# Scores from stacked keys and queries: pairs of heads over 128 rows, laid out through DRAM

## The edit

Keys and queries of two heads are stacked: rows 0 to 31 hold the high keys of a pair (two heads of 16 rows), 32 to 63 the low keys, 64 to 95 the high keys again, 96 to 127 ones; against them stand high queries, high queries, low queries, and minus the maximum. The queries of a pair hold a zero for the other head. One product of 200 columns then gives the scores of two heads, so a unit has four products of 200 columns. A head's scores for the maximum come from the first 96 rows, 361 columns as before, now with the low parts. The rows are brought to their places by way of DRAM: one write of the queries, one of the keys, and three reads of each. GpSimd makes the pairs (`q_pairs`) in place of the blocks. Splitting on ScalarE and VectorE goes over 128 rows at once. The first two chunks of the token stage (`lead_...`) both come after the last batch.

```diff
+        qd = pair("q_of_pairs", [128, 2, KH, 2, LQ], BF16)
+        k2 = pair("k_hi_and_lo", [128, 2, KH, LK], BF16)
+        q_rows = [nc.dram_tensor(f"q_of_pairs_rows{s}", (128, 2 * KH * 2 * LQ), BF16, kind="Internal").ap() ...]
+        k_rows = [nc.dram_tensor(f"k_rows{s}", (128, 2 * KH * LK), BF16, kind="Internal").ap() ...]
+        kt = several(3, "k_stacked", [128, HP, LK], BF16)
+        qt = several(3, "q_stacked", [128, HP, 2, LQ], BF16)
...
+                def keep_q(b):
+                    s = b % 2
+                    sp.wait_ge(qd_done, 2 * b + 2)
+                    sp.dma_start(q_rows[s], qd[s][...]).then_inc(q_kept[s], 16)
+                def keep_k(b):
+                    s = b % 2
+                    wait_emptied(sp, "K1", b)
+                    sp.dma_start(k_rows[s], k2[s][...]).then_inc(k_kept[s], 16)
+                def stack_q(b):
+                    s, w = b % 2, b % 3
+                    sp.wait_ge(q_kept[s], 16 * (b // 2 + 1))
+                    if b > 2:
+                        sp.wait_ge(scores_done, 6 * (b - 2))
+                    src = q_rows[s].rearrange("(g p) (l c) -> l p g c", g=4, l=2)
+                    for c in range(2):
+                        sp.dma_start(qt[w][32 * c:32 * c + 32, ...], src[0]).then_inc(qt_loaded[w], 16)
+                    sp.dma_start(qt[w][64:96, ...], src[1]).then_inc(qt_loaded[w], 16)
+                def stack_k(b):
+                    s, w = b % 2, b % 3
+                    sp.wait_ge(k_kept[s], 16 * (b // 2 + 1))
+                    src = k_rows[s].rearrange("(g p) (l c) -> l p g c", g=4, l=2)
+                    for c in range(3):
+                        sp.dma_start(kt[w][32 * c:32 * c + 32, ...], src[c % 2]).then_inc(kt_loaded[w], 16)
+                for t in range(-2, B):
+                    if has(t + 4):
+                        sp.wait_ge(norm_done, t + 3)
+                        load_ctx(sp, ins, m, t + 4, t % 2)
+                    if has(t + 2):
+                        keep_q(t + 2)
+                        keep_k(t + 2)
+                        stack_q(t + 2)
+                        stack_k(t + 2)
+                    if t % 2 == 0 and has(t):
+                        zero_rows(t // 2)
...
-                def q_blocks_high(b): ...
-                def q_blocks_low(b): ...
+                def q_pairs(b):
+                    s = b % 2
+                    wait_emptied(pool, "Q", b)
+                    if b > 1:
+                        pool.wait_ge(q_kept[s], 16 * (b // 2))
+                    for l, src in enumerate((qh, ql)):
+                        nc.gpsimd.tensor_tensor(
+                            qd[s][:, l, :, :, :], src[:, :, :].unsqueeze(2).to_broadcast([128, KH, 2, LQ]),
+                            m.first_or_second[:, :]..., ALU.mult).then_inc(qd_done, 1)
...
                 def scores_for_max(b, h, clips):
                     if h == 0:
-                        pe.wait_ge(qb_done, 2 * b + (2 if clips else 1))
+                        pe.wait_ge(qt_loaded[b % 3], copies(b // 3 + 1))
+                        pe.wait_ge(kt_loaded[b % 3], copies(b // 3 + 1))
...
-                    nc.tensor.matmul(bank, qbh[b % 3][:, k, j, :], keys, start=not clips, stop=True
-                                     ).then_inc(max_filled[h % 2], 1)
+                    nc.tensor.matmul(mring[i][0:LQ, 0:LK], qt[b % 3][ALL, 2 * g + k, i, :], kt[b % 3][ALL, 2 * g + k, :],
+                                     start=True, stop=True).then_inc(max_filled[i], 1)
...
                     if not clips:
-                        for c in range(2):
-                            high(c)
-                            last = low(c, slice(0, 128))
+                        for g in range(4):
+                            last = product(g, slice(0, 128), True, True)
```

More of the change, by code:

```diff
@@ L16 @@
 HG = H // 4
+HP = H // 2
 KT = 3
@@ L87, in setup @@
         inside = sb("inside_bound", [1, 1])
-        half = sb("half_rows", [128, 4])
+        quarter = sb("quarter_rows", [128, HH])
         np_ = ctx.enter_context(nc.psum_tensor("row_norm_psum", [128, 512], F32))
@@ L144, in _ @@
             nc.vector.tensor_copy(m.ident_b[:, :], m.ident[:, :])
-            nc.vector.tensor_copy(m.headmask_b[:, :], m.headmask[:, :])
-            for c in range(2):
-                nc.vector.tensor_tensor(m.pairmask_b[:, 4 * c:4 * c + 4], m.headmask[:, 0:4], m.headmask[:, 4:8],
-                                        ALU.add)
-            nc.vector.reduce_sum(half[:, :], m.ident[:, :].rearrange("p (o i) -> p i o", o=2)[:, 0:4, :], axis=X
+            nc.vector.reduce_sum(m.first_or_second[:, :], m.headmask[:, :].rearrange("p (g i) -> p i g", i=2),
+                                 axis=X)
+            nc.vector.reduce_sum(quarter[:, :], m.ident[:, :].rearrange("p (o i) -> p i o", o=4)[:, 0:HH, :], axis=X
                                  ).then_inc(zeroed, 1)
             dve.wait_ge(zeroed, 2)
-            nc.vector.tensor_copy(m.half_b[:, :], half[:, :])
+            nc.vector.tensor_copy(m.quarter_b[:, :], quarter[:, :])
             nc.vector.tensor_copy(m.expert_f[:, :], m.expert_u[:, :])
@@ L326, in attention @@
         cT = sb("ctx_over_std_T", [128, KH, LK])
-        qd = sb("q_hi_twice", [128, KH, 2, LQ], BF16)
+        qh = sb("q_hi", [128, KH, LQ], BF16)
         ql = sb("q_lo", [128, KH, LQ], BF16)
-        ks = several(3, "k_hi_and_lo", [128, HG, LK], BF16)
-        k1 = several(3, "k_hi_and_ones", [128, HG, LK], BF16)
+        qd = pair("q_of_pairs", [128, 2, KH, 2, LQ], BF16)
+        k2 = pair("k_hi_and_lo", [128, 2, KH, LK], BF16)
+        q_rows = [nc.dram_tensor(f"q_of_pairs_rows{s}", (128, 2 * KH * 2 * LQ), BF16, kind="Internal").ap()
+                  for s in range(2)]
+        k_rows = [nc.dram_tensor(f"k_rows{s}", (128, 2 * KH * LK), BF16, kind="Internal").ap() for s in range(2)]
+        kt = several(3, "k_stacked", [128, HP, LK], BF16)
+        qt = several(3, "q_stacked", [128, HP, 2, LQ], BF16)
         v = several(3, "v", [128, KT, H, 2 * DH])
-        qbh = several(3, "q_block_hi", [128, KH, HH, LQ], BF16)
-        qbl = several(3, "q_block_lo", [128, KH, HH, LQ], BF16)
         mx = pair("score_max", [LQ, H])
@@ L380, in attention @@
         mneg_cleared = sem("minus_max_spread_cleared")
-        k1_ones = sem("k_ones_set")
-        k1_copied = [sem(f"k_hi_copied{s}") for s in range(3)]
         mrow_done = sem("minus_max_rows_done")
+        qt_cleared, kt_ones = sem("q_stacked_cleared"), sem("k_stacked_ones_set")
+        q_kept = [sem(f"q_rows_written{s}") for s in range(2)]
+        k_kept = [sem(f"k_rows_written{s}") for s in range(2)]
+        qt_loaded = [sem(f"q_stacked{s}") for s in range(3)]
+        kt_loaded = [sem(f"k_stacked{s}") for s in range(3)]
         raw_done = sem("raw_scores_done")
@@ L422, in score_banks, with slots, copies @@
             return mbanks if b == B - 1 and u % 2 else scores
-        def own(c):
-            return slice(64 * c, 64 * c + 64)
+        HIGH, ALL, MAX = slice(0, 64), slice(0, 96), slice(96, 128)
+        def slots(k):
+            return slice(k, HP, 2)
+        def copies(n):
+            return 16 * 3 * n
         def either(eng, program):
@@ L451, in _ @@
[L451 to L457, removed]
+                def keep_q(b):
+                    s = b % 2
+                    sp.wait_ge(qd_done, 2 * b + 2)
+                    sp.dma_start(q_rows[s], qd[s][:, :, :, :, :].rearrange("p l k i q -> p (l k i q)")
+                                 ).then_inc(q_kept[s], 16)
@@ new lines, in stack_k @@
+                def stack_k(b):
[3 more added lines that the diff above has]
+                    for c in range(3):
+                        sp.dma_start(kt[w][32 * c:32 * c + 32, :, :].rearrange("p (g k) t -> p g (k t)", k=KH),
+                                     src[c % 2]).then_inc(kt_loaded[w], 16)
+                sp.wait_ge(kt_ones, 3)
+                sp.wait_ge(qt_cleared, 3)
@@ new lines, in _ @@
+                for t in range(-2, B):
[9 more added lines that the diff above has]
+                        zero_rows(t // 2)
+                    if t == B - 2:
@@ L491, in rstd_and_shift @@
                                             ).then_inc(rstd_step, 1)
[L493 to L501, removed]
@@ L503, in q_blocks_low @@
-                def q_blocks_low(b):
-                    wait_emptied(pool, "Q", b)
[L505 to L509, removed]
+                def q_pairs(b):
+                    s = b % 2
+                    wait_emptied(pool, "Q", b)
+                    if b > 1:
[3 more added lines that the diff above has]
+                            qd[s][:, l, :, :, :], src[:, :, :].unsqueeze(2).to_broadcast([128, KH, 2, LQ]),
+                            m.first_or_second[:, :].unsqueeze(1).unsqueeze(3).to_broadcast([128, KH, 2, LQ]),
+                            ALU.mult).then_inc(qd_done, 1)
@@ L511, in max_rows @@
                 def max_rows(b, k):
```

(99 more changed lines are left out.)

48 lines of the change are left out of this document (14 added, 34 removed).

## The program it belongs to

```python
q = (Qn @ Wq.T).reshape(B, LQ, H, DH_Q)      # 32, 100, 16, 16
k = (Kn @ Wk.T).reshape(B, LK, H, DH_Q)      # 32, 361, 16, 16
L = jnp.einsum('bqhd,bkhd->bhqk', q, k) / TEMP
L = jnp.clip(L, -10000.0, 10000.0)
A = jax.nn.softmax(L, axis=-1)
```

## The kernel as it stood

| | |
|---|---|
| median of three runs | 1110.61 us |
| profiled execution: its time, its span | 1102.89 us, 1101.2 us |
| TensorE matmul busy (PE) | 1021.4 us, 93% |
| VectorE (DVE) | 674.9 us, 61% |
| GpSimd (POOL) | 719.6 us, 65% |
| ScalarE (ACT) | 581.6 us, 53% |
| mean granted TensorE clock | 0.974 of full speed |
| 400 to 500 us: PE, DVE, ACT, POOL busy | 100.0, 80.0, 72.9, 79.1 us |
| 400 to 500 us: granted clock, share of the DMA engines, rate | 1.00, 0.17, 45 GB/s |

### Profiler output for the unedited kernel

How to read it: one execution, slowest core, us unless ns; L and a number is a source line. 1 busy time by engine, 2 the same in 40 slices (tenths; PEclk the granted TensorE clock), 3 DMA queues, 4 the chain that set the end, 5 groups by cost and what they waited for, 6 DMA issues and landing times. The chain is left out here.

```text
span 1101.2 us, 21140 instructions
## 1 busy us (share of the span) xinstructions
PE 1021.4 (93%) x7428; PEld 684.6 (62%) x7428; DVE 674.9 (61%) x1988; ACT 581.6 (53%) x1096; POOL 719.6 (65%) x999
## 2 busy tenths in 40 slices
PE   2699999999999999999999874999999999999994
PEld 1467777777776777777776643566555655665662
DVE  4578787878778787878878755788822211221221
ACT  0567677777767777776767654766502111111110
POOL 2568788787878788787878743365642556556555
PEclk8899999999999999999999996899999999999998
DMA  6211112021111102121111002131122444665622
GB/s 192 60 55 35 48 44 57 22 62 40 43 39 47 54 23 61 41 51 32 47 54 54 28 2 81 30 84 54 38 78 80 111 91 115 137 118 111 135 60 21
DMA packets 73183, 69.71 MB, mean 63 GB/s; under 512 B 29416, under 2 KB 64128, under 8 KB 73082
## 3 DMA queue, kind: packets, MB, share of 16 engines
q1 hardware_dynamic: 40928, 59.73, 19.5%
q0 software_dynamic: 30720, 7.92, 5.3%
q10 hardware_dynamic: 1434, 0.75, 0.3%
HBM read 43.02 MB, written 26.33 MB: 63 GB/s over the span
## 5 line engine op out<-in xcount | busy, mean ns | idle before, releaser
L671 DVE TENSOR_REDUCE score_max<-max_ring 100x1 f32<-100x361 f32 x512 | 264.2, 527 | 113.8 <-PE max_ring L1016 107.3
L831 ACT ACTIVATE probs<-scores 121x800 f32<-121x800 f32 x189 | 158.2, 837 | 49.7 <-PE scores L1045 48.3
L515 POOL TENSOR_TENSOR q_block_lo<-minus_max_T,half_rows_bf 64x400 bf16<-64x400 bf16 x128 | 109.6, 856 | 95.2 <-ACT minus_max_T L869 87.9
L1016 PE MATMUL max_ring<-k_hi_and_lo,q_block_hi 128*100 128x361 bf16 x512 | 164.6, 326 | 3.0 <-DVE score_max L671 2.7
L1713 POOL DMA_INDIRECT out<-y,output_row x64 | 126.7, 1980 | 26.1 <-issue 26.1
L1797 ACT ACTIVATE expert_silu<-gate_psum 128x500 f32<-128x500 f32 (+1 forms) x48 | 28.1, 585 | 209.9 <-PE up_psum L1750 209.9
L1041 PE MATMUL scores<-q_block_hi,k_hi_and_lo 128*121 128x400 bf16 x378 | 130.5, 345 | 0.0
L1827 DVE TENSOR_TENSOR hidden<-expert_silu,up_psum 128x500 f32<-128x500 f32 (+1 forms) x48 | 32.4, 674 | 154.7 <-ACT expert_silu L1797 154.7
L1045 PE MATMUL scores<-q_block_lo,k_hi_and_ones 128*121 128x400 bf16 x378 | 125.7, 333 | 0.0
L496 POOL TENSOR_TENSOR q_block_hi<-q_hi_twice,pairmask_bf 128x800 bf16<-128x800 bf16 x64 | 95.9, 1519 | 26.8 <-ACT q_hi_twice L816 26.8
L1077 PE MATMUL sum_bank<-probs,v 120*32 120x100 f32 (+1 forms) x3072 | 105.7, 255 | 5.6 <-ACT probs L831 5.3
(11 more groups left out here) (212 smaller groups left out, 1937.0 us busy)
## 6 DMA issues: line engine op xcount, KB each, us to landing
ctx_raw<-in_ctx SPq DMA_DIRECT2D x32, 360.0 KB
expert_rows_weighted<-zeros SPq DMA_DIRECT2D x16, 503.9 KB
rows<-expert_rows_weighted SPq DMA_DIRECT2D x16, 503.9 KB
k_hi_and_ones<-k_hi_and_lo SPq DMA_DIRECT2D x64, 90.2 KB, 2.3
expert_gate<-in_w_gate SPq DMA_DIRECT2D x16, 352.0 KB, 5.9
expert_up<-in_w_up SPq DMA_DIRECT2D x16, 352.0 KB, 8.1
expert_down<-in_w_down SPq DMA_DIRECT2D x16, 256.0 KB, 2.8
x<-in_x SPq DMA_DIRECT2D x8, 400.0 KB
```

The source lines that it names most:

```text
L515: nc.gpsimd.tensor_tensor(qbl[b % 3][other, k, 4 * c:4 * c + 4, :], mT[other, :].unsqueeze(1).to_broadcast([64, 4, LQ]), m.half_b[other, : ...
L671: nc.vector.reduce_max(mx[b % 2][:, h ^ 4:(h ^ 4) + 1], mring[h % 2][0:LQ, 0:LK], axis=X).then_inc(max_emptied[h % 2], 1)
L831: nc.scalar.activation(probs[u % 2][0:KN[u % KT], :, :].rearrange("p (c h) q -> p c (h q)", c=2), score_banks(b, u)[0:KN[u % KT], :, 0:4 * ...
L1016: nc.tensor.matmul(bank, qbh[b % 3][:, k, j, :], keys, start=not clips, stop=True).then_inc(max_filled[h % 2], 1)
```

## Timing with the edit

Change in run time: +4.2%.

The changed kernel takes 1156.12 us, the median of four runs (1152.70 to 1157.27), against 1109.13 us before: ratio 1.0423, 95% interval 1.0387 to 1.0459. It is slower by 4.2%, and outside the range that was given.

A forecast was written before the change was run, and what follows sets the result against it. TensorE was taken to bound attention but wait each step for the keys through DRAM: 10.95 + 7.5 = 18.45 us, saving 21 us over 30 steps; 1110.6 - 21 + 10 (filling) = 1100 us, range 1064 to 1142.

The forecast's parts named there:

- TensorE's own gain: Attention stage: score products of 200 instead of 400 columns give back 2.0 us per step, 17.1 us by TensorE alone.
- The new limit: Each attention step: cannot be shorter than 10.95 us to the end of k_low plus 7.5 us through DRAM, 18.45 us.
- the chain: From the end of k_low to the next step's first score-for-max product: key write, reads, issues and semaphores, 7.5 us.
- the work in front of the chain: Step start to end of second-half k_low: 12.86 us less 1.3 (shorter units) and 0.6 (one k_low instruction), about 10.95 us.
- The issues and semaphores: Issuing and signalling the key write and reads between k_low and the first product: 0.4 us in all.
- the read itself: Reading 555 kB of stacked keys from DRAM: 1.9 us fixed plus 2.0 us.
- The write: Writing 370 kB of keys to DRAM after k_low: 1.9 us fixed plus 1.3 us.
- the filling: Pipeline start, where nothing hides the keys' way through DRAM: gives back about 10 us.
- The strongest way to slower: Keys through DRAM take 9.0 instead of 7.5 us, by late writes or queued requests: step 19.95 us, time 1144 us.

## Looking back

### Why the prediction was wrong

It forecast 1100 us, a little faster, from a step of 18.45 instead of 19.14 us; measured were 1156 us, 4.2% slower, and a step of 20.58 us. The main cause is the wait of TensorE, at the start of every step, for the keys' way through DRAM, together with the clock that this wait costs. With the keys sent in two halves, by heads, so that the first products of a step need only the half that is ready 2.8 us earlier, the same products and bytes on the same queue took 1053 us, ratio 0.9529, and a step 17.21 instead of 20.58 us.

- **TensorE's own gain was right.** Products of 200 columns were said to bring a step from 19.14 to 17.1 us. Without the wait it is 17.21 us, both with the keys in two halves and with the keys' way left out after three batches.
- **The new limit was right in kind.** A step was said to be as long as the time until the second half of the keys is split, plus the chain of write, reads and issues: 10.95 + 7.5 = 18.45 us. It is that sum, with other terms: 12.11 + 8.47 = 20.58. Over 28 steps this lost 38.9 us, where 0.69 us per step were to be gained.
- **The step that failed first: the work in front of the chain was taken at full clock.** The sum had the wait in it, but no price for what the wait does to the clock. In the steps where the clock stayed up the keys were split 10.8 us into the step, as predicted. But in 21 of 27 the granted clock was at half, 1.2 GHz, after the wait, and TensorE began the next step slowly, so that the mean was 12.11, 1.2 us more than predicted. That lengthens the time to the next chain, so the loss comes again in such steps. Twelve useless products in the wait kept the clock up, brought the 12.11 to 10.92 us, and took the ratio from 1.0423 to 1.0223. The page "TensorE: Matmul & The Clock Gate" of the Trainium skill says (Part 1, "What's actually happening") that the array's clock is throttled by default and that activity releases it. The trace agrees: 0.50 after a wait of 2.47 us, 1.00 with the wait filled.
- **Mis-sized: the chain, 8.47 instead of 7.5 us.** The issues and semaphores were put at 0.4 us in all, but three reads issued by one queue take 1.25 us, and the product starts when the last of them has landed: from their first issue to the product 4.90 us passed, of which the read itself, put at 3.9 us, took 4.0. The write was put at 3.2 us from bandwidth and a fixed part; it landed after 2.7 to 3.1 us in 15 of 27 steps and after 4.0 to 4.6 in 12. That this came from the reads of the queries on the same engines is not so: with these reads left out after three batches it was 2.8 and 4.7 us in turn. The traces show another companion: in all 12 late steps, and beside the data of none of the other 15, a queue that the profile lists as one of instructions moved a packet of 16 KB while the write ran. In a late write of the run without these reads, eight of its 128 packets started only when this one had ended. No run took these packets away, so this is read and not tried. "DMA: Bandwidth & Descriptors" of the Trainium skill says (section "Queues, rings and completion order") that one copy is split over up to 16 rings. The trace agrees: the eight packets that trailed are a sixteenth of the write's 128.
- **Mis-sized: the filling, 20 instead of 10 us.** Only the chain had been counted there. The larger tiles that GpSimd clears before it makes the first batch's reciprocal deviation (which the normalisation needs) pushed TensorE's first transposes from 31.30 to 38.29 us. With the clearing moved behind it, on top of the keys in two halves, they started at 27.65 instead of 40.65 us, and the ratio went from 0.9529 to 0.9443.
- **Not counted: the end, which gave back some 6 us.** Both first chunks of the token stage now follow the last batch; their last instruction on VectorE ended some 16 us after the last transposes of weighted sums instead of 11, and what follows these transposes is 6.1 us longer. But the last three steps, where the pipeline runs empty, are 11.8 us shorter, the last of them 8.8 instead of 12.9 us, now that no token chunk stands in it. This is read from the two traces and was not tried. This gain was not forecast either; without it the miss would have been larger.
- **The strongest way to slower was named in kind:** a chain of 9.0 us, because writes land late or requests queue behind one another, with 1144 us. The chain came to 8.5, and the clock, which was not named, more than made up the rest; the range stopped at 1142.

### What to carry to other kernels

Before data are sent on a detour that ends in front of an in-order engine, find the first instruction that needs them and the last that makes them: here not the sum of traffic but the time between these two decided, and splitting the transfer so that each part was sent when it was ready turned 4% slower into 5% faster. A wait on TensorE is to be priced with the slow restart behind it, and requests on one queue with the time to issue each. A landing is better taken as a range than as one number: here it came in two kinds, some 1.4 us apart. Tiles that grow should be looked up in the start as well, where their clearing may stand in front of the first useful instruction.

### What the runs showed of the hardware

- In the changed kernel TensorE waited 1.1 to 3.5 us at the start of 27 steps. The granted clock was 0.50 for 3 us or more about the restart in 21 of them and stayed at 1.00 in 6, one of which had waited 2.82 us, while one with 1.56 us fell. With twelve products in the wait the time to the end of k_low was that of the full clock in 25 of 27.
- The sync queue took 0.35 us to issue a write of 128 rows and 0.42 us for each read of stacked keys.
- The same write of 361 KB into DRAM landed after 2.7 to 3.1 us in 15 steps and after 4.0 to 4.6 us in 12, the latter each time with a 16 KB packet of an instruction queue beside it. With no reads of queries beside it the two kinds remained; in a late one a sixteenth of the write's packets started when the instruction packet had ended.
- A DMA rate of 120 instead of 67 GB/s beside the same computation left the step at 17.21 us.
